# Issuing the software queue's first loads without waiting for the hardware queues' second chunk

**Profile.** One profiled execution on the slowest core, in us unless ns is written; L12 is line 12 of the kernel. 1 busy time (PEld: TensorE's weight loads), 2 busy tenths in 40 slices (PEclk: granted clock), 3 DMA queues, 4 the chain that ended last, 5 costly groups with the idle time before them and its releaser, 6 DMA issues.

```text
span 1578.3 us, 19159 instructions; the slowest of 8 cores (1573.7 to 1578.3 us)
## 1 busy us (share of the span) xinstructions
PE 1548.5 (98%) x7312; PEld 695.0 (44%) x7312; DVE 761.9 (48%) x824; ACT 215.7 (14%) x360; POOL 31.1 (2%) x62
## 2 busy tenths in 40 slices
PE   6999999999999999999999999999999999999997
PEld 2444444444444444444444444444444444444443
DVE  0687642444543278666343354351445442452754
ACT  4101111212122111211100011000111000111011
POOL 1100000000000000000000000000000000000000
PEclk9999999999999999999999999999999999999999
DMA  9975559233487263432210021210113100131022
GB/s 173 168 128 97 96 97 166 41 67 80 85 134 129 66 205 61 99 105 82 70 51 1 30 71 49 70 50 1 47 54 104 45 19 0 47 112 33 34 107 80
DMA packets 72248, 124.50 MB, mean 79 GB/s; under 512 B 37856, under 2 KB 46048, under 8 KB 65888
## 3 DMA queue, kind: packets, MB, share of 16 engines
q0 software_dynamic: 8352, 50.86, 19.0%
q1 hardware_dynamic: 63232, 71.38, 15.3%
q10 hardware_dynamic: 576, 1.05, 0.3%
HBM read 157.34 MB, written 8.39 MB: 105 GB/s over the span
## 4 chain that ended last, share of the span: by engine, by line
PE 95%; DMA 2%; DVE 1%; ACT 1%; issue 0%; DVEq 0%; ACTq 0%; SPq 0%; POOLq 0%
PE pb L601 28%; PE pb L549 28%; PE pb L439 18%; PE pb L490 7%; PE pb L334 7%; PE pb L473 5%; DMA s_pt<-s_p 1%; DMA s_wf<-wq 1%; PE pb L568 1%; DMA s_wq<-wq 1%; PE pb L579 1%; ACT s_p L662 0%; PE pb L607 0%; PE pb L561 0%; DMA s_x1t<-s_x1b 0%
## 5 line engine op out<-in xcount | busy, mean ns | idle before, releaser
L549 PE MATMUL pb<-s_x1t,s_wu 128*128 128x512 bf16 x2048 | 447.9, 379 | 1.0 <-DVE s_wu L908 1.0
L601 PE MATMUL pb<-s_wd,s_x 128*128 128x512 bf16 x2048 | 448.3, 379 | 0.0
L601 PEld LDWEIGHTS pb<-s_wd,s_x 128*128 128x128 bf16 x2048 | 199.8, 98 | 242.8 <-issue 2.8
L549 PEld LDWEIGHTS pb<-s_x1t,s_wu 128*128 128x128 bf16 x2048 | 198.0, 98 | 242.8 <-issue 8.3
L908 DVE SCALAR_TENSOR_TENSOR s_wu<-s_q8u,s_su 128x2048 bf16<-128x2048 int8 x64 | 146.5, 2291 | 210.1 <-PE pb L549 200.5
L973 DVE TENSOR_TENSOR s_z<-pb,s_z 128x512 f32<-128x512 f32 x128 | 87.3, 690 | 247.8 <-PE pb L601 209.3
L688 ACT ACTIVATE s_x<-pb,s_bup 128x512 bf16<-128x512 f32 x128 | 77.5, 689 | 703.7 <-PE pb L568 703.7
L924 DVE SCALAR_TENSOR_TENSOR s_wd<-s_q8d,s_sd 128x4096 bf16<-128x4096 int8 x32 | 140.8, 4417 | 0.8 <-DMA s_q8d<-dnq 0.8
L490 PE MATMUL pb<-s_wo,s_ct 128*128 128x512 bf16 x512 | 111.2, 379 | 0.0
L334 PE MATMUL pb<-s_xq,s_wq 128*128 128x512 bf16 x480 | 103.8, 379 | 1.6 <-DMA s_wq<-wq 1.6
L490 PEld LDWEIGHTS pb<-s_wo,s_ct 128*128 128x128 bf16 x512 | 50.1, 98 | 60.4
(11 more groups left out here) (125 smaller groups left out, 891.6 us busy)
## 6 DMA issues: line engine op xcount, KB each, us to landing
s_q8u<-upq SPq DMA_DIRECT2D x64, 256.0 KB, 3.0
s_q8d<-dnq SPq DMA_DIRECT2D x32, 512.0 KB, 4.7
s_w<-wk POOLq DMA_DIRECT2D x8, 1024.0 KB, 18.5
s_w<-xk POOLq DMA_DIRECT2D x8, 1024.0 KB, 19.3
s_w<-wv POOLq DMA_DIRECT2D x8, 1024.0 KB, 8.8
s_z<-xr SPq DMA_DIRECT2D x8, 1024.0 KB, 19.7
s_wo<-wo POOLq DMA_DIRECT2D x8, 1024.0 KB, 17.9
y<-s_z SPq DMA_DIRECT2D x16, 512.0 KB, 3.5
```

Source lines behind the costliest of these rows:

```text
L549: mm = e.matmul(pb[bank][:, :], s_wu[:, u % 4, c, :], s_x1t[:, c, b * 512:b * 512 + 512], start=(c == 0), stop=False)
L601: mm = e.matmul(pb[n % 8][:, :], s_x2[:, c, i * 128:i * 128 + 128], s_w[:, db % 2, c, :], start=(c == 0), stop=(c == 15 and g < LAST))
```

**Starting point.**

| | us |
|---|---|
| median of 3 runs | 1580.22 |
| lowest and highest | 1579.41 and 1580.91 |
| the profiled execution | 1580.02 |
| its span on the slowest core (core 3) | 1578.3 |
| spans of all cores | 1573.7 to 1578.3 |
| TensorE busy (x7312 matmuls) | 1548.5 (98%) |
| VectorE, ScalarE, GpSimd busy | 761.9, 215.7, 31.1 |
| software queue | 50.86 MB, 19.0% of 16 engines' span |

**Computes.**

```python
def attn(x, w_qkv, b_qkv, w_out, b_out):
    qkv = einsum('bsh,oh->bso', x, w_qkv) + b_qkv
    q, k, v = split(qkv, 3, axis=-1)
    probs = softmax(einsum('bqh,bkh->bqk', q, k) / sqrt(2048))
    context = einsum('bqk,bkh->bqh', probs, v)
    return einsum('bsh,oh->bso', context, w_out) + b_out

def ffn(x, ...):
    w_up, w_down = dequant4bit(...).T        # (q - 7.5) * scale
    h = relu(x @ w_up + b_up + x @ w_up_lora_a @ w_up_lora_b)
    return h @ w_down + b_down + h @ w_down_lora_a @ w_down_lora_b

x = layernorm(x + attn(x, ...))
x = layernorm(x + ffn(x, ...))
```

**Change tried.** GpSimd's two waits are taken out. Its first nine loads (weight pieces 1 to 3 of group 0, the input of group 1 and its four weight pieces, the input of group 2) are issued as soon as the program starts. Sizes, order and queues of all loads stay as they are.

```diff
         def gpsimd_prog(e):
-            e.wait_ge(d_w0[1], 16)
-            e.wait_ge(d_x0[1], 16)
             for n in range(1, 4):
                 e.dma_start(s_wq[:, 0, n, :, :], wq[0, n, :, :, :]).then_inc(d_wq[0][n], 16)
             for g in range(1, 4):
```

**Effect.** The kernel now needs 0.83% more time.

The changed kernel took 1593.45 us (median of 4 runs, 1592.70 to 1594.17) beside 1580.36 us of the kernel before: a ratio of 1.0083, 95% interval 1.0066 to 1.0101, or 13.1 us slower. Slower was forecast, but the time lies above the range. Some executions run in a slower state of the chip, and the medians given here are those of the others.

The account below looks back on a forecast made before the run. The prediction took the start of Q's 480 gapless products, held by the fourth chunk and first weights, as the bound. Delays of 1.5 + 2 + 2, some 5.5 us, gave 1585.3 us, 8 in 10 between 1580.5 and 1591.5.

Parts of the forecast that it names:

- the start of the 480 products sets the end: Q on TensorE: from 23.54 us 480 products run without a gap, so moving their start moves the end by as much.
- some 1.6 us of waiting: Before Q's 480 products: idle from 21.93 us until the software queue's first weights land at 23.30; all the change can remove.
- the traffic put in front of the chunks: First 24 us: software queue loads issued from the first microsecond share the engines with all four chunks, delaying them; slower 70%.
- contended step: Between successive input chunks: 3.9 us each with the software queue full; three put the fourth at 22.2, 1.5 us late overall.
- the input transfer behind the weights: Software queue: 1 MB input transfer met by the fourth chunk, about 6.5 us of all engines, of which 2 us counted.
- the forecast's 5.5 us: Predicted slowdown before Q's 480 products: 1.5 + 2 + 2 us, less a little for uneven turns of the queues.
- The first chunk was to slip by 2 us: First input chunk, cast at 10.38 us before: estimated to come 2 us later.

**Why the kernel became slower, and where the prediction missed.**

**The main cause.** Q's first input and weights come in four chunks on two hardware queues, each chunk is cast when it has landed, and TensorE can run the other 480 products of Q without a gap only behind the fourth. The early issue put the software queue's packets among those of the two hardware queues, and the three queues, as the counts show, share the engines by turns of packets and not by need. From 14 to 18 us on the slowest core they moved 102, 99 and 102 packets, and the software queue's third of the packets took 58.4% of the engines' time. The fourth chunk was therefore cast at 29.8 us on average of the cores, 12.3 us later than the 17.5 of before. Two runs show the cause on one chip: with the software queue held back until that chunk had landed, its cast came at 16.4 us, and with the software queue's loads issued at once (and products of a zero tile on TensorE in the waits) it came at 28.5 us. A third shows the rule: with the same bytes in packets twice as large for the last two chunks, the counts stayed alike (54, 55, 50) and both chunks were cast at 22.3 us, in place of 20.0 and 28.5. The Trainium skill, "DMA: Bandwidth & Descriptors", section "Queues, rings and completion order", says that each engine goes round the queues that have work and changes between them at packet boundaries; the equal counts agree with such turns. A packet of that page typically holds some 9 to 17 descriptors, and the packets counted here are rows of mostly 2, 4 and 8 KB, so the counts do not show after how many rows an engine changes queue.

**The sum, by the means of the eight cores.** The fourth chunk costs 12.3 us. The lower clock costs 1.6 us in that chunk's eight products and 0.35 us in the first of the 480 behind them. About 1.5 us between the chunk's cast and the start of the 480 are gone: there were 4.37 us in before, of which the cast, the step to TensorE and the products at the full clock need 2.84. Only a part of this was the wait for the software queue's first weights, which the profile of before shows on cores 2 and 3 (1.46 and 1.61 us); on cores 0, 1 and 5 TensorE did not wait at all there, but was still at the products of the earlier chunks. Together 12.3 + 1.6 + 0.35 - 1.5 = 12.7 us; the end of Q moved by 12.8 us and the time by 13.1.

**What held.**
- That the start of the 480 products sets the end, so that a delay there passes through undiminished: 12.8 us at the end of Q, 12.6 us in the mean span.
- That the early issue can remove no more than some 1.6 us of waiting, for the software queue's first weights. That wait is gone from the chain. The 1.6 us were those of the slowest core.
- That the traffic put in front of the chunks is worth more than that, and the kernel becomes slower.

**What failed: the size of a contended step.** The forecast took 3.9 us for each of the three steps from one chunk's landing to the next, from the last step of the kernel before, and called the software queue full there. It was not: from 14 to 18 us it moved 30 packets, in 23.5% of the engines' time, as its first loads had been issued only at 13.15 us. The steps of the changed kernel were 4.4, 6.8 and 8.7 us on average, 20 us in all where the forecast had 11.7 and 2 more for the input transfer behind the weights. These 6 us are most of what lies between the forecast's 5.5 us and the measured 13.1. A better measure was in the same trace, from 18 to 22 us, where the software queue had the engines nearly to itself:

```profile
q0 software_dynamic: 148, 0.55, 95.4%
q1 hardware_dynamic: 91, 0.02, 3.6%
```

Its 148 packets took 95.4% of 64 engine-microseconds, 0.41 us each, which is more than the packets of both hardware queues together (0.16 and 0.10 us in the changed kernel). With 128 rows of input and 128 of weights in a chunk and as many packets of the software queue between them, a step is by an estimate 128 x (0.41 + 0.16 + 0.10) over 16 engines, 5.4 us, and three are 16. That would have been nearer and still short of the 20 us. What the runs show of the rest: packets took longer at times (with only the weights ahead, one of the input took 0.29 us from 18 to 22 us on core 3), and a chunk waits for its last rows (on core 1 of the changed kernel the input's queue had moved 2.01 MB by 22 us, and 0.12 MB more by 30 us). Why this is so stays open.

**Smaller misses.** The first chunk was to slip by 2 us and slipped by 0.2 (9.7 to 9.9 us on average), because the software queue's first packets came late: from 6 to 10 us it moved 46 on core 1, beside 159 and 189. The transfer of the next group's input behind the weights was counted as 2 us, and it is worth no more: with the software queue's first three weight pieces alone ahead the fourth chunk was cast 2.1 us earlier than with everything ahead, where two executions with the same loads differ by 1.3 us. The clock was not in the sum. It is a real but small term: with products of a zero tile in the two waits the granted clock stayed at 1.00 on the slowest core, the fourth chunk's products took 1.89 us there instead of 3.57, and the fourth chunk itself was still cast at 28.5 us. The Trainium skill, "TensorE: Matmul & The Clock Gate", section "Part 1: The HAM clock gate (the "warmup" mystery)", says that the clock is either half or full and falls when TensorE is idle; the 0.50 and 1.00 of the windows around the waits, with mixtures only where a change lies inside a window, agree.

**What stays open.** The changed kernel was not timed beside the four runs that varied it, so how many microseconds each of them wins against it is known from the traces better than from the times. No run here shows the issue point with the least total; with the software queue held back to the fourth chunk, two chunks further than in before, the kernel took 1583.70 us, 4.2 us more than before. What makes the later steps longer than the packets' prices give is not shown either.

**What to carry to other kernels.**

A wait in front of a DMA can be there for the sake of other transfers: before it is taken out, ask which queue's data is needed first and how long one packet of each queue keeps an engine, because here the queues with work moved equal numbers of packets, whatever was needed first. The price of contention is read from a stretch in which both queues have packets waiting, counted in the trace; a step between two landings is no such measure while one of the queues is still starting. Where a first load must come early beside a busy queue, larger rows win it a larger share (the fourth chunk was cast at 22.3 instead of 28.5 us here, though the third, joined with it, came 2.3 us later).

**What the runs showed of the hardware that was not expected.**

- The software queue starts slowly at the beginning of the program. Issued at 1.57 us, its first packets on core 1 were moved between 7 and 8 us; the hardware queues, issued at 1.06 us, moved theirs from 2 to 3 us on. Issued at 17.97 us on core 7, in the run that held it back, its first were moved between 20 and 21 us, and on core 4, issued at 15.97 us, between 17 and 18 us.
- The profile's granted clock reads 1.00 where TensorE's first products already run at half speed: on core 0 of the changed kernel the first eight, from 12.02 us, took 3.57 us, the same as eight at a granted 0.50, and eight at full speed take 1.89 us.
